# Probabilities times values as one fp32 product instead of three fp16 products

**Profile.** One profiled execution on the slowest core, in us unless ns is written; L12 is line 12 of the kernel. 1 busy time (PEld: TensorE's weight loads), 2 busy tenths in 40 slices (PEclk: granted clock), 3 DMA queues, 4 the chain that ended last, 5 costly groups with the idle time before them and its releaser, 6 DMA issues.

```text
span 618.6 us, 13701 instructions
## 1 busy us (share of the span) xinstructions
PE 488.7 (79%) x4203; PEld 414.3 (67%) x4203; DVE 424.5 (69%) x1443; ACT 382.4 (62%) x1348; POOL 396.1 (64%) x577
## 2 busy tenths in 40 slices
PE   3889999999989999999899899999762008777700
PEld 2677889988878887988788788878542006555500
DVE  4678888989878887997888798698673203333303
ACT  3588888988878877887788788778631003222200
POOL 1255555547885887688688858867857662666640
PEclk9989999999998998999999999999986557999965
DMA  6999093002100200110020001003401004767669
GB/s 181 347 308 361 24 311 99 19 3 80 34 9 2 75 6 0 34 42 7 0 62 21 0 11 32 7 2 115 136 1 29 6 7 94 119 109 120 95 121 330
DMA packets 56096, 51.93 MB, mean 84 GB/s; under 512 B 7746, under 2 KB 54505, under 8 KB 56052
## 3 DMA queue, kind: packets, MB, share of 16 engines
q1 hardware_dynamic: 45300, 45.04, 23.8%
q0 software_dynamic: 10752, 6.35, 7.4%
HBM read 33.74 MB, written 34.42 MB: 110 GB/s over the span
## 4 chain that ended last, share of the span: by engine, by line
POOL 30%; issue 19%; PE 14%; DVE 13%; DMA 12%; ACT 7%; SPq 3%; POOLq 1%; DVEq 0%
POOL expert_rows L1019 14%; DMA token_sums<-q_parts 8%; POOL prob L1058 8%; PE bank L375 8%; POOL norm L1031 5%; ACT prob L639 4%; DVE prob L918 3%; PE bank L481 2%; PE bank L519 2%; DVE nb L927 2%; POOL v_l L1038 1%; DMA arena<-token_sums 1%; DVE pT_l L889 1%; DMA q_parts<-expert_rows 1%; DMA arena<-L_xattn_Wq 1%
## 5 line engine op out<-in xcount | busy, mean ns | idle before, releaser
L1058 POOL TENSOR_SCALAR prob<-prob,rps 128x128 f32<-128x128 f32 x256 | 100.8, 394 | 80.2 <-DVE rps L956 63.2
L1019 POOL DMA_INDIRECT expert_rows<-sendbuf,slot_idx x112 | 114.1, 1019 | 34.6 <-issue 29.5
L639 ACT ACTIVATE prob<-prob,nb 128x128 f32<-128x128 f32 x256 | 99.2, 390 | 18.8 <-DVE nb L927 18.4
L375 PE MATMUL bank<-xT_h,arena 128*128 128x256 f16 x512 | 99.8, 283 | 3.1 <-DVE xT_l L753 3.1
L1031 POOL TENSOR_TENSOR norm<-norm_arg,mhalf 128x5 f32<-128x5 f32 x65 | 77.1, 1187 | 28.4 <-DVE norm_arg L903 23.4
L481 PE MATMUL bank<-wo_h,oT_h 128*128 128x256 f16 x256 | 70.2, 274 | 9.6 <-DVE oT_l L894 9.5
L519 PEld LDWEIGHTS bank<-ones,q_sq 128*128 128x128 f32 x512 | 67.6, 194 | 11.6 <-ACT q_sq L623 3.0
L1075 POOL DMA_INDIRECT token_sums<-q_parts x32 | 49.5, 1547 | 39.3 <-DVE q_parts L980 26.8
L918 DVE SCALAR_TENSOR_TENSOR prob<-bank,norm,mask_sb 128x128 f32<-128x128 f32 x256 | 71.6, 341 | 2.1 <-PE bank L375 2.1
L375 PE MATMUL bank<-xT_l,arena 128*128 128x256 f16 x256 | 72.3, 282 | 0.0
L481 PE MATMUL bank<-wo_h,oT_l 128*128 128x256 f16 x256 | 69.9, 273 | 0.0
(11 more groups left out here) (146 smaller groups left out, 1355.7 us busy)
## 6 DMA issues: line engine op xcount, KB each, us to landing
expert_rows<-empty_row SPq DMA_DIRECT2D x1, 4624.0 KB, 22.0
q_parts<-expert_rows SPq DMA_DIRECT2D x32, 144.5 KB, 2.4
arena<-token_sums SPq DMA_DIRECT2D x8, 512.0 KB, 8.1
arena<-L_ffn_w_gate_up SPq DMA_DIRECT2D x2, 1792.0 KB, 10.6
arena<-L_ffn_w_gate_up SPq DMA_DIRECT2D x2, 1280.0 KB, 12.7
token_sums<-zeros SPq DMA_DIRECT2D x1, 2176.0 KB, 14.8
xg<-x SPq DMA_DIRECT2D x8, 256.0 KB, 3.3
cg<-ctx SPq DMA_DIRECT2D x8, 256.0 KB, 2.8
```

Source lines behind the costliest of these rows:

```text
L375: mm = pe.matmul(out_ap, lhsT=w, rhs=m, start=(n == 0), stop=(n == len(terms) - 1))
L639: ins = act_e.activation(p_h, p_h, ACT.Exp, bias=nb[r % 2][:, h:h + 1], accum_out=psm[r % 2][:, h:h + 1])
L1019: pool.indirect_dma_start(out=table, out_offset=bass.IndirectOffsetOnAxis(ap=idx[:, bb, k:k + 1], axis=0), in_=rows[:, bb, :], in_offset=N ...
L1058: ins = pool.tensor_scalar(prob[k][:, h, :], prob[k][:, h, :], rps[k][:, h:h + 1], P_SCALE, ALU.mult, ALU.mult)
```

**Starting point.**

| what | us |
|---|---|
| time, median of 3 runs (lowest, highest) | 618.96 (617.64, 619.83) |
| span of the profiled execution | 618.6 |
| TensorE busy (matmul) | 488.7 |
| VectorE busy | 424.5 |
| GpSimd busy | 396.1 |
| ScalarE busy | 382.4 |

**Computes.**

```
q = layernorm(x) @ Wq + bq                 # 16 heads of 128
k, v = ctx @ Wk + bk, ctx @ Wv + bv        # 4 heads of 128, each shared by 4 query heads
q, k = rmsnorm(q) * qn_w, rmsnorm(k) * kn_w
p = softmax(q @ k.T + mask)
x2 = x + (p @ v) @ Wo
h = layernorm(x2)                          # then the 8 best of 64 experts for each token
out = x2 + routed(silu(h @ Wg) * (h @ Wu) @ Wd)
```

**Patch.** The transposed probabilities are copied from PSUM to one fp32 tile by ScalarE, and multiplied with the fp32 values in one matmul. The subtractions that made the low parts (VectorE for the probabilities, GpSimd for the values) and the copy that made the high part of the values (ScalarE) are gone. The keys and values of a unit stay in one of 8 buffers, not 2, and VectorE's two waits for a free buffer are gone. The factor of 1024 on the probabilities, and the one that took it away after the product, are gone.

```diff
-        v_h, v_l = sb("v_h", [P, NKV, GS, HD], F16), sb("v_l", [P, NKV, GS, HD], F16)
+        kv_sb = sb("kv_sb", [P, UPG, 2 * HD])
...
-        kv_sb = [sb(f"kv_sb{n}", [P, 2 * HD]) for n in range(2)]
...
-        pT_h, pT_l = sb("pT_h", [P, HPG * P], F16), sb("pT_l", [P, HPG * P], F16)
+        pT = sb("pT", [P, HPG * P])
...
-                    wait(pe, pT_split, U)
+                    wait(pe, pT_ready, U)
...
-                    pe.wait_ge(pT_split, U + 1)
-                    pe.wait_ge(v_split, U + 1)
+                    pe.wait_ge(pT_ready, U + 1)
                     wait(pe, oT_split, U)
-                    products(oT_ps[:, :], [(v_h[:, g, b, :], pT_h[:, :]), (v_h[:, g, b, :], pT_l[:, :]),
-                                           (v_l[:, g, b, :], pT_h[:, :])]).then_inc(pv_done, 1)
+                    products(oT_ps[:, :], [(kv_sb[:, r, HD:2 * HD], pT[:, :])]).then_inc(pv_done, 1)
...
-                    act_e.copy(pT_h[:, :], pT_ps[:, :]).then_inc(pTh_ready, 1)
+                    act_e.copy(pT[:, :], pT_ps[:, :]).then_inc(pT_ready, 1)
...
-                    act_e.copy(v_h[:, gw, bw, :], kv_sb[rw % 2][:, HD:2 * HD]).then_inc(vh_ready, 1)
...
-                    act_e.activation(oT_h[:, :, :].rearrange("p h t -> p (h t)"), oT_ps[:, :], ACT.Copy,
-                                     scale=PV_DOWN).then_inc(oTh_ready, 1)
+                    act_e.copy(oT_h[:, :, :].rearrange("p h t -> p (h t)"), oT_ps[:, :]).then_inc(oTh_ready, 1)
...
-                def transposed_low():
-
-                    dve.wait_ge(pTh_ready, U + 1)
-                    dve.tensor_tensor(pT_l[:, :], pT_ps[:, :], pT_h[:, :], ALU.subtract).then_inc(pT_split, 1)
...
-                    wait(dve, v_split, W - 1)
-                    wait(dve, kn_ready, W - 1)
-                    dve.tensor_tensor(kv_sb[rw % 2][:, :], m0[:, 0:2 * HD], bkv[:, rw // GS, :, :].rearrange("p t d -> p (t d)"),
+                    dve.tensor_tensor(kv_sb[:, rw, :], m0[:, 0:2 * HD], bkv[:, rw // GS, :, :].rearrange("p t d -> p (t d)"),
                                       ALU.add).then_inc(kv_copied, 1)
...
-                    pool.wait_ge(vh_ready, W + 1)
-                    pool.tensor_tensor(v_l[:, gw, bw, :], kv_sb[rw % 2][:, HD:2 * HD], v_h[:, gw, bw, :],
-                                       ALU.subtract).then_inc(v_split, 1)
...
-                        ins = pool.tensor_scalar(prob[k][:, h, :], prob[k][:, h, :], rps[k][:, h:h + 1], P_SCALE, ALU.mult, ALU.mult)
+                        ins = pool.tensor_scalar(prob[k][:, h, :], prob[k][:, h, :], rps[k][:, h:h + 1], None, ALU.mult)
```

More of the change, by code:

```diff
@@ L41 @@
 K_SCALE = 2.0**5
-P_SCALE = 2.0**10
-PV_DOWN = 1.0 / P_SCALE
 OUT_DOWN = 1.0 / (Q_SCALE * W_SCALE)
@@ L68 @@
 SPLIT_LATER = {-5: (3,), -4: (4,), -2: (5,), 0: (6,), 2: (7,), 4: (8,)}
-PT_LATER = (2,)
 ROUTE_STEPS = 19
@@ L185, in xattn_moe_program @@
             sem(n) for n in ("q_done", "q_squared", "q_split", "sumsq_done", "rq_arg"))
-        kv_done, kv_copied, ssk_ready, rk_arg, norm_ready, kn_ready, vh_ready, v_split = (
-            sem(n) for n in ("kv_done", "kv_copied", "ssk_ready", "rk_arg", "norm_ready", "kn_ready", "vh_ready", "v_split"))
+        kv_done, kv_copied, ssk_ready, rk_arg, norm_ready, kn_ready = (
+            sem(n) for n in ("kv_done", "kv_copied", "ssk_ready", "rk_arg", "norm_ready", "kn_ready"))
         kT_done, kTh_ready, kT_split = sem("kT_done"), sem("kTh_ready"), sem("kT_split")
@@ L191, in xattn_moe_program @@
             sem(n) for n in ("s_done", "s_masked", "nb_ready", "exp_done", "rps_ready", "prob_ready"))
-        pT_done, pTh_ready, pT_split, pv_done, oTh_ready, oT_split, wo_done = (
-            sem(n) for n in ("pT_done", "pTh_ready", "pT_split", "pv_done", "oTh_ready", "oT_split", "wo_done"))
+        pT_done, pT_ready, pv_done, oTh_ready, oT_split, wo_done = (
+            sem(n) for n in ("pT_done", "pT_ready", "pv_done", "oTh_ready", "oT_split", "wo_done"))
         x2_ready, ln2_st, ln2_mv, ln2_arg, ln2_pow, row_ready = (
@@ L594, in slot @@
                     act_e.wait_ge(kv_copied, U + AHEAD_K + 1)
-                    act_e.activation(k_sq[:, :], kv_sb[rw % 2][:, 0:HD], ACT.Square,
+                    act_e.activation(k_sq[:, :], kv_sb[:, rw, 0:HD], ACT.Square,
                                      accum_out=ssk[:, :]).then_inc(ssk_ready, 1)
@@ L631, in slot @@
                     wait(act_e, kT_done, W - 1)
-                    act_e.activation(kn[rw % 2][:, :], kv_sb[rw % 2][:, 0:HD], ACT.Copy,
+                    act_e.activation(kn[rw % 2][:, :], kv_sb[:, rw, 0:HD], ACT.Copy,
                                      scale=norm[:, (r + AHEAD_K - 1) % UPG, NF - 1:NF]).then_inc(kn_ready, 1)
@@ L893, in slot @@
                     flat = "p h t -> p (h t)"
-                    dve.scalar_tensor_tensor(oT_l[:, :, :].rearrange(flat), oT_ps[:, :], PV_DOWN,
-                                             oT_h[:, :, :].rearrange(flat), ALU.mult, ALU.subtract).then_inc(oT_split, 1)
+                    dve.tensor_tensor(oT_l[:, :, :].rearrange(flat), oT_ps[:, :], oT_h[:, :, :].rearrange(flat),
+                                      ALU.subtract).then_inc(oT_split, 1)
                 if has(U + AHEAD_K - 1, NU):
@@ L921, in slot @@
                 side(2)
-                if has(U, NU) and r not in PT_LATER:
-                    transposed_low()
                 if has(U + AHEAD_S, NU):
@@ L928, in slot @@
                 side(3)
-                if has(U, NU) and r in PT_LATER:
-                    transposed_low()
                 side(4)
@@ L1032, in slot @@
                                        ALU.pow).then_inc(norm_ready, 1)
-                if has(U + AHEAD_K, NU):
-                    W, rw = U + AHEAD_K, (r + AHEAD_K) % UPG
-                    gw, bw = rw // GS, rw % GS
-                    pool.wait_ge(vh_ready, W + 1)
-                    pool.tensor_tensor(v_l[:, gw, bw, :], kv_sb[rw % 2][:, HD:2 * HD], v_h[:, gw, bw, :],
-                                       ALU.subtract).then_inc(v_split, 1)
                 if r == LN1_SLOT + 1 and has(i + 2, NG):
```

**Forecast.** The prediction took TensorE to bound the kernel where the change acts. It summed 12 us (fp32 product) + 2 us (weight load) - 5 us (relief) = +9 us, giving 628 us, with a range of 620 to 636 us.

**Outcome.** Change in run time: +0.91%.

| | median us | lowest to highest | ratio to before, 95% interval |
|---|---|---|---|
| before | 619.83 | 617.64 to 622.80 | |
| after | 626.28 | 622.51 to 627.05 | 1.0091 (1.0067 to 1.0115) |

The kernel is slower by 6.5 us. The profiled execution of the kernel after is its quickest (622.51 us, span 620.7 us), so the two traces differ by less than the medians. Every ratio here is of runs in the chip's fast state; one slow run of the kernel before, at 2775.82 us, is left out.

The account below looks back on a forecast made before the run.

Parts of the forecast that it names:

- TensorE bounds the kernel where the change acts: Between 50 and 460 us TensorE is busy 385.93 of 410.00 us, so only 24.1 us are left standing still.
- +12 us for the fp32 product, +2 us for its weight load: On TensorE: the fp32 product adds 0.19 us per unit, 12 us over 64 units; an unhidden weight load adds 2 us.
- the forecast of 0.85 us: On TensorE: one fp32 matmul of 512 columns takes 0.85 us, where the three fp16 matmuls take 0.66 us.
- -5 us of relief: Of 90 us removed from VectorE, GpSimd and ScalarE, 5 us come back, through TensorE's 24.1 us of waiting.
- Three relieved engines with GpSimd ahead of the probabilities are what really paces the units: Way to faster: most of TensorE's waiting goes, 18 us back against 12 us added, 613 us; chance of faster 0.13.

**Why the prediction was right in sign and size, and wrong in its reasons.**

**The main cause.** The kernel became slower because the change took the second multiplication out of GpSimd's scaling of the probabilities. With one multiplication that instruction takes 602 ns (median), with two 372 ns. It stands in the queue of GpSimd, and it is this queue, with the ring of waits that runs through it once per unit, that paces the units. With the second multiplication put back, by 1.0, the changed kernel took 602.84 us where it had taken 626.28 us. With the one multiplication, and the factor of 1024 gone with it, as the only change to the kernel before, the time rose from 620.04 to 639.77 us.

**The sum as it was measured.** Leaving out the low parts of probabilities and values, with three fp16 products kept, took 17.5 us off (from 620.04 to 602.55 us). Going on to the fp32 product, with ScalarE's copy of the values and VectorE's waits for a free buffer gone as well, added 0.3 us (602.84 us). The scaling with one multiplication added 23.4 us (626.28 us). These are steps of one path from the kernel before to the kernel after, so they add up by themselves, to +6.2 us; taken in another order the steps have other sizes, as the scaling cost 19.7 us in the kernel before.

**"TensorE bounds the kernel where the change acts": wrong.** The step went from a busy share to a bound: 385.93 of 410 us. With the low parts left out, and as many matmuls of the same sizes, the kernel took 17.5 us less, so TensorE did have room. In the kernel before, the fp16 matmuls of 256 columns are recorded at 0.27 us each and start every 0.11 us:

```profile
299.74 0.27 PE L481 MATMUL bank<-wo_h,oT_h 128*128 128x256 f16 x1
...
299.85 0.27 PE L481 MATMUL bank<-wo_l,oT_h 128*128 128x256 f16 x1
```

So a stall shorter than the difference leaves no idle time in the record. The Trainium skill says in "Perfetto Trace Analysis", section "Identifying the Most-Contended Engine", that the matmul busy share doesn't tell how near TensorE is to its limit, and to take the busy share of the weight loads, among others. By that rule, the trace agrees: the weight loads were busy for 336.19 of 410 us, 82%, which leaves room. But the share tells the kernels apart only by little: between 100 and 400 us it was 253.01 of 300 us, 84%, before the change, and 262.28 us, 87%, in the changed kernel with the second multiplication put back, where TensorE leads the chain shown below. The same section takes the engine with the highest occupancy as the one to work on first. Here GpSimd, with 297.22 of 410 us the lowest of the five busy times, set the pace, and the measurement decides.

What showed it before the change was the chain of waits: the work that ended last, followed back over the whole span, at each step to what released it or to the instruction before it on its engine. These are its shares by engine ("issue" is time in which an engine waited for nothing that the profile shows), for the kernel before, then for the changed kernel, then for the kernel before without the low parts, then for the changed kernel with the second multiplication back:

```profile
POOL 30%; issue 19%; PE 14%; DVE 13%; DMA 12%; ACT 7%; SPq 3%; POOLq 1%; DVEq 0%
```

```profile
POOL 33%; PE 21%; issue 17%; DMA 13%; ACT 7%; DVE 5%; SPq 3%; POOLq 1%; DVEq 0%
```

```profile
POOL 32%; issue 21%; PE 18%; DMA 14%; DVE 6%; ACT 5%; SPq 3%; POOLq 1%; DVEq 0%
```

```profile
PE 63%; DMA 13%; issue 6%; DVE 5%; ACT 4%; POOL 4%; SPq 3%; POOLq 0%; DVEq 0%
```

GpSimd (POOL) leads in the first three. TensorE (PE) leads only in the last, where GpSimd is quick and the product is in fp32.

**"+12 us for the fp32 product, +2 us for its weight load": the 12 us right on TensorE, both wrong for the time.** The product takes 0.86 us from start to start, as the forecast of 0.85 us said, against 0.66 us for three fp16 products. The Trainium skill gives the reason in "FP8 and Floating Point Precision", section "TensorE Precision Notes": a true fp32 product is four passes through the array. The trace agrees: 0.86 / 0.66 = 1.30, near four passes to three. But most of these 0.20 us per unit fell into TensorE's waiting: with the product as the only change the time rose by 2.9 us (ratio 1.0047, interval 1.0029 to 1.0066). What the product alone costs once GpSimd is relieved wasn't measured: the 0.3 us above are net of further relief, and TensorE leads the chain there, so it need not be free. For the 2 us of the weight load no row was given. In the changed kernel no idle time is recorded ahead of the product or its loads; around 304 us the loads start 0.11 us ahead of the matmuls. With the product as the only change, it still waited for VectorE's subtraction; in two of the three units between 295 and 310 us the loads then start together with the matmuls, and the product takes 0.96 us from start to start. So a load that isn't hidden cost 0.10 us in a unit.

**"-5 us of relief": too small by more than three times.** It was worked out as a share of TensorE's recorded waiting. The low parts alone measured 17.5 us: 13 us with GpSimd's subtraction of the values alone left out (ratio 0.9791), 5 us with VectorE's of the probabilities alone (ratio 0.9919).

**What the prediction didn't count at all** is the scaling. The diff shows the line, and the forecast put it at nothing, without a reason. That step is worth +23.4 us.

**"Three relieved engines with GpSimd ahead of the probabilities are what really paces the units"** stood in the prediction as the way to a faster kernel, at 613 us; with its own 2 us for the weight load, which this sum leaves out, it would be 615 us. Of this mechanism GpSimd's part was the true one. It led to a slower kernel since GpSimd's work grew, by 54.6 us in the scaling against 27.1 us saved. So the time fell into the range by luck, by errors that cancelled: along the path above, the fp32 product and its load were put 13.7 us too high (14 against 0.3 us, which holds ScalarE's relief as well) and the relief 12.5 us too low (5 against 17.5 us), 26.2 us together, against 23.4 us of a cost that wasn't seen.

**What to carry to other kernels.**

Look at the chain of waits before the busy shares: an engine that is busy 72% of a stretch can pace it, when its queue holds links of a ring that is gone round once per unit, and one that is recorded 94% busy can have room. Go through a diff for every instruction whose form changes on an engine that paces, also where it seems to do less, and measure it in the trace after. Here the better half of the change, with the second multiplication kept, makes a kernel of 602.84 us. Whether the fp32 product adds anything to that half isn't shown, as the kernel before without the low parts, which computes less, took 602.55 us.

**What was not expected of the hardware.**

GpSimd's multiplication of a 128x128 fp32 tile by one number per partition takes 602 ns (592 at the least) as one multiplication, and 368 to 375 ns (361 at the least) as two (medians), in place in both forms. One multiplication was slow in the changed kernel and in the kernel before, and two were quick in both and in four variants of the kernel before, whether the second factor is 1024 or 1.0, so it comes from the form. Why the shorter form is the slower one was not looked into, and stays open.
